# First layer's front reordered, second layer's routing cut into pieces inside the attention loop, and a new order behind the loop

### What is the reference?

```python
def ffn(x):                                   # on layernorm(x), N = 2048 tokens, E = 32 experts, G = 8 groups, K = 4
    shared = silu(x @ sg) * (x @ su) @ sd
    xn = l2norm(x)
    group_scores  = xn @ l2norm(group_centroids).T
    expert_scores = xn @ l2norm(expert_centroids).T + bias
    # the best 4 of 8 groups stay, then the best 4 experts; gates = softmax of their scores
    pos = cumsum(one_hot(flat_e))             # place of a token within its expert
    keep = pos < capacity                     # capacity = 320
    buf[e, pos] = x[token]                    # scatter of rows, 32 experts x 320 slots
    out_e = (silu(buf @ wg) * (buf @ wu)) @ wd
    return shared + sum over k of gate_k * keep_k * out_e[e_k, pos_k]

x = x + 0.5 * ffn(layernorm(x))
x = x + attention(layernorm(x))               # 16 heads, latent 64, causal softmax
x = x + 0.5 * ffn(layernorm(x))
```

### What does the change do?

Front: the zero fill of the expert buffer goes in 8 DMAs in place of 4, and starts when an eighth of the zeros is written; the third and fourth part of x, and the weights, are loaded behind it. VectorE's zeros for the attention move behind the routing of the first four tiles, and so does the second half's last part of the layer norm; the counts of the first four tiles are asked for earlier.

Second layer, first half: only the scores stay between the batches; groups, experts and the one-hot table go as two pieces each (four tiles a piece) into steps of the loop's second batch. The slots come later among the row items (index 17 in place of 2).

Second layer, second half: the pieces for the six late tiles are placed up to four steps earlier, and 16 in place of 12 of their scatters are placed within the loop's steps. Behind the loop the last attention unit's projection and the routing of the last two tiles go ahead of most of the shared expert.

```diff
-S_STAT, S_ROWS, S_TURN, S_SCORE = FIRST[V_LAST - 1] - 2, FIRST[V_LAST - 1], FIRST[V_LAST - 1] + 1, FIRST[V_LAST] - 1
-S_GROUP, S_EXP, S_HOT, S_GATE, S_COUNT = [FIRST[V_LAST] + k for k in (1, 3, 4, 4, 6)]
+S_STAT, S_ROWS, S_TURN, S_SCORE = [O_STEPS[0] + k for k in (14, 16, 17, 27)]
+S_GROUP, S_EXP, S_HOT, S_GATE, S_COUNT = [O_STEPS[0] + k for k in (29, 31, 33, 33, 35)]
+B_GROUP, B_EXP, B_HOT = [tuple(HALF + k for k in pair) for pair in ((1, 4), (7, 9), (11, 14))]
+B_GATE = HALF + 11
-SCAT_LAST = list(range(S_COUNT + 3, len(STEPS) + 5))
+SCAT_LAST = list(range(S_COUNT + 2, len(STEPS) + 5))
...
-        items.insert(2, ("C", L1))
+        items.insert(17, ("C", L1))
...
-            for h in range(1, 4):
+            x_in_part(1)
+            zt = Kz[0][:].rearrange("p h t -> p (h t)").bitcast(F32)
+            xb_flat = xbuf.rearrange("(p c) d -> p (c d)", p=P)
+            sp.wait_ge(s_zero, 1)
+            for k in range(FILLS):
+                sp.dma_start(xb_flat[:, k * ZROW:(k + 1) * ZROW], zt[:, 0:ZROW]).then_inc(s_fill, 16)
+            for h in range(2, 4):
                 x_in_part(h)
             sp.wait_ge(s_zero, 2)
+            sp.wait_ge(s_ones, 2)
...
-            zero_k(0, s_zero)
+            zero_k(0, s_zero, 0, ZROW)
+            zero_k(0, s_zero, ZROW, HG * T)
...
+            def attention_zeros():
+                nc.vector.memset(rden[0][:], 1.0).then_inc(s_ones, 1)
+                nc.vector.memset(M[:], 0.0)
+                for k in range(4):
+                    nc.vector.memset(Qx[k % 2][:].bitcast(F32)[:, k // 2 * 512:k // 2 * 512 + 512], 0.0)
+                link(nc.vector.memset(mxp[:], -3.0e38))
...
+            ln_first()                       # VectorE, the front of the first layer
+            for step in route_steps:
+                step(0)
+            ln_rows(0, 0, 1, *LN_FIRST[1])
+            attention_zeros()
+            for h in (2, 3):
+                dve.wait_ge(s_x[h], 16)
+            ln_stats(1, 0, HT)
+            ln_spread(1, None, 0, HT)
+            route_scores(1)
+            ln_rows(1, 1, None, 0, HT)
+            for step in route_steps[1:]:
+                step(1)
+            for step in route_steps:
+                step(2)
...
-            for step in route_steps[:-1]:    # VectorE, between the batches
-                step(L1)
+            route_scores(L1)
...
+                    for at, step in ((B_GROUP, route_groups), (B_EXP, route_experts), (B_HOT, route_hot)):
+                        if N in at:          # VectorE, in the loop
+                            step(L1, at.index(N))
...
             def last_part():                 # VectorE, behind the loop
                 last_norms()
-                hidden_rows(1, 0)
                 for k in LAST_ROWS[0:2]:
                     row_item(k)
                 last_stats(1)
                 ln_rows(5, 1, 1, *LN_LAST[1])
-                for k in LAST_ROWS[2:4]:
-                    row_item(k)
+                row_item(LAST_ROWS[2])
+                hidden_rows(1, 0)
+                row_item(LAST_ROWS[3])
                 for step in (route_groups, route_experts, route_hot):
                     step(5)
+                row_item(LAST_ROWS[4])
                 hidden_rows(1, 1)
-                row_item(LAST_ROWS[4])
...
             def last_part():                 # TensorE, behind the loop
-                gate_up_rows(1, 0)
-                pe.wait_ge(row_done, two[0] - 1)
                 pe.wait_ge(norm_done, U_LAST)
-                out_early(two[0])
+                for k in two:
+                    pe.wait_ge(row_done, k - 1)
+                    out_early(k)
                 replicate()
-                pe.wait_ge(row_done, two[1] - 1)
-                out_early(two[1])
+                gate_up_half(1, 0, 0)
                 pe.wait_ge(last_norm, 1)
                 for k in two:
                     out_late(k)
-                gate_up_rows(1, 1)
+                gate_up_half(1, 0, 1)
                 for k in LAST_ROWS[2:4]:
                     row_item(k)
+                gate_up_rows(1, 1)
                 down_rows(1, 0)
```

More of the change, by code:

```diff
@@ L82 @@
 LN_TURN = {0: 0, 1: 1, 2: 2, 4: 3, 5: 4}
+FILLS = 8
+ZROW = SLOTS * DX // P // FILLS
 TC = 256
@@ L347, in program @@
         s_zero1 = sem("s_zero1")
+        s_ones = sem("s_ones")
         s_fill = sem("s_fill")
@@ L559, in _ @@
                     sp.wait_ge(s_zero1, 1)
-                    sp.wait_ge(s_fill, 64)
+                    sp.wait_ge(s_fill, 16 * FILLS)
                     sp.wait_ge(s_filly, 32)
@@ L600, in _, with zero_k @@
         def _(pool):
-            def zero_k(k, done):
-                nc.gpsimd.memset(Kz[k][:].rearrange("p h t -> p (h t)").bitcast(F32), 0.0).then_inc(done, 1)
-            zero_k(0, s_zero)
+            def zero_k(k, done, a, b):
+                nc.gpsimd.memset(Kz[k][:].rearrange("p h t -> p (h t)").bitcast(F32)[:, a:b], 0.0).then_inc(done, 1)
+            zero_k(0, s_zero, 0, ZROW)
+            zero_k(0, s_zero, ZROW, HG * T)
             def scatter(L, H, lo, hi):
-                pool.wait_ge(s_fill, 16 * 4)
+                pool.wait_ge(s_fill, 16 * FILLS)
                 for t in range(lo, hi):
@@ L666, in _ @@
             scatter(0, 1, 0, HT)
-            zero_k(1, s_zero1)
+            zero_k(1, s_zero1, 0, HG * T)
             results(0)
@@ L682, in load_table @@
             def load_table(function):
-                nc.scalar.activation(table[:, n_tables[0]:n_tables[0] + 1], cst[0:1, C_ONE:C_ONE + 1], function)
+                nc.scalar.activation(table[:, n_tables[0] % 16:n_tables[0] % 16 + 1], cst[0:1, C_ONE:C_ONE + 1], function)
                 n_tables[0] += 1
@@ L725, in last_part @@
             def last_part():
+                ln_std_dev(5, 1)
+                load_table(ACT.Silu)
                 silu_rows(1, 0)
-                ln_std_dev(5, 1)
-                silu_rows(1, 1)
                 gates(5)
                 load_table(ACT.Silu)
-                for q in (2, 3):
+                for q in range(1, 4):
                     silu_rows(1, q)
@@ L813, in heads @@
                             high_part(k)
-                    if N == FIRST[V_ROUTE] + 1:
+                    if N == B_GATE:
                         gates(L1)
@@ L827, in heads @@
                     unit_out(step, b)
[L829 to L838, removed]
+            ln_std_dev(0, 0)
+            centroid_norm()
+            ln_scaled(0, 0, (0,))
+            ln_std_dev(0, 1)
+            gates(0)
+            ln_scaled(0, 0, (1,))
+            ln_std_dev(1)
+            ln_scaled(1, 1)
+            gates(1)
+            gates(2)
             shared(0)
@@ L879, in _ @@
             tt, ts, stt = nc.vector.tensor_tensor, nc.vector.tensor_scalar, nc.vector.scalar_tensor_tensor
[L880 to L885, removed]
+            nc.vector.memset(wcw, 0.0).then_inc(s_ones, 1)
             nc.vector.memset(xn[:, :, D:DX], 0.0)
@@ L962, in ln_first @@
                 ln_spread(0, 0, *LN_FIRST[0])
+                centroid_squares()
                 ln_rows(0, 0, 0, *LN_FIRST[0])
-                centroid_squares()
+                centroids()
                 dve.wait_ge(s_x[1], 16)
                 ln_stats(0, *LN_FIRST[1])
-                centroids()
+                dve.wait_ge(s_ct, 1)
+                nc.vector.tensor_copy(cenT[:], PS[:, 6, 0:G + E]).then_inc(s_ctc, 1)
                 ln_spread(0, 1, *LN_FIRST[1])
                 halves()
-                ln_rows(0, 0, 1, *LN_FIRST[1])
-                dve.wait_ge(s_ct, 1)
-                nc.vector.tensor_copy(cenT[:], PS[:, 6, 0:G + E]).then_inc(s_ctc, 1)
             def route_scores(f):
@@ L986, in route_scores, with part_of, route_groups @@
                     .then_inc(sc_read if f <= L1 else row_done, 1)
-            def route_groups(f):
+            def part_of(f, part):
                 H, a, b = ROUTES[f]
+                return (H, a, b) if part is None else (H, a + (b - a) // 2 * part, a + (b - a) // 2 * (part + 1))
+            def route_groups(f, part=None):
+                H, a, b = part_of(f, part)
                 n = b - a
@@ L1013, in route_groups, with route_experts @@
                 link(tt(mkf, mkf, pnf, ALU.add))
-            def route_experts(f):
-                H, a, b = ROUTES[f]
+            def route_experts(f, part=None):
+                H, a, b = part_of(f, part)
                 n = b - a
@@ L1021, in route_experts @@
                 link(ins)
-                tt(gd[:, H, a:b], v8[:, a:b, 0:K], v8[:, a:b, 0:1].broadcast_to([P, n, K]), ALU.subtract).then_inc(gd_ready, 1)
+                ins = tt(gd[:, H, a:b], v8[:, a:b, 0:K], v8[:, a:b, 0:1].broadcast_to([P, n, K]), ALU.subtract)
+                if part != 0:
+                    ins.then_inc(gd_ready, 1)
                 for t in range(a, b):
@@ L1026, in route_experts, with route_hot @@
                 link(nc.vector.tensor_copy(eif[:, a:b], i8[:, a:b, 0:K]))
```

(26 more changed lines are left out.)

### Where does the old version spend its time?

One profiled execution on the slowest core, in us unless ns is written; L12 is line 12 of the kernel. 1 busy time (PEld: TensorE's weight loads), 2 busy tenths in 40 slices (PEclk: granted clock), 3 DMA queues, 4 the chain that ended last, 5 costly groups with the idle time before them and its releaser, 6 DMA issues.

```text
span 1014.5 us, 16251 instructions
## 1 busy us (share of the span) xinstructions
PE 868.1 (86%) x5039; PEld 720.4 (71%) x5039; DVE 579.4 (57%) x1677; ACT 410.1 (40%) x809; POOL 331.4 (33%) x326
## 2 busy tenths in 40 slices
PE   2359499993689899999999699999999996999984
PEld 2255388883368788888894478989888863788873
DVE  8743155553567776665752666667537734455544
ACT  2101133331335466555643355656535451333323
POOL 1777466665000001010010001761100065366660
PEclk9999699997799999999999699999999998999996
DMA  8920355653540020224011002320012021456636
GB/s 336 318 77 26 98 159 172 193 169 102 166 125 17 16 52 22 67 80 115 23 50 23 0 11 70 107 68 23 22 42 53 12 69 53 138 165 175 192 91 209
DMA packets 97475, 99.09 MB, mean 98 GB/s; under 512 B 15225, under 2 KB 82699, under 8 KB 96646
## 3 DMA queue, kind: packets, MB, share of 16 engines
q1 hardware_dynamic: 88198, 85.98, 29.0%
q0 software_dynamic: 9216, 12.33, 3.9%
HBM read 58.62 MB, written 38.60 MB: 96 GB/s over the span
## 4 chain that ended last, share of the span: by engine, by line
PE 66%; DVE 13%; POOL 8%; issue 7%; DMA 3%; SPq 1%; ACT 1%; POOLq 0%; DVEq 0%; ACTq 0%
PE PS L1618 20%; PE PS L1507 8%; PE PS L1496 7%; PE PS L1576 7%; POOL xbuf L617 7%; PE PS L1497 7%; PE PS L1601 6%; DVE mxp L1188 3%; PE PS L1515 2%; PE PS L1473 2%; PE PS L1638 2%; DVE xs L1170 1%; PE PS L1604 1%; PE PS L1579 1%; DMA yg<-ybuf 1%
## 5 line engine op out<-in xcount | busy, mean ns | idle before, releaser
L1618 PE MATMUL PS<-pT,area_v 128*128 128x256 f32 (+1 forms) x1280 | 303.6, 360 | 0.0
L1188 DVE TENSOR_REDUCE mxp<-PS 128x2 f32<-128x512 f32 (+1 forms) x320 | 196.9, 630 | 124.3 <-PE PS L1576 67.1
L824 ACT ACTIVATE pT<-PS 128x512 f32<-128x512 f32 (+1 forms) x320 | 176.7, 554 | 214.6 <-PE PS L1604 114.2
L1618 PEld LDWEIGHTS PS<-pT,area_v 128*128 128x128 f32 x1280 | 212.3, 193 | 14.0
L647 POOL TENSOR_TENSOR area_o<-area_o,rden 128x512 f32<-128x512 f32 x31 | 39.5, 1275 | 471.3 <-DMA rden<-den 471.3
L661 POOL DMA_INDIRECT ybuf<-area_o,yidx x160 | 155.4, 971 | 111.9 <-issue 41.4
L1576 PE MATMUL PS<-Kz,Qx 128*128 128x256 f32 (+1 forms) x640 | 168.1, 355 | 14.2 <-DVE mxp L1188 11.1
L617 POOL DMA_INDIRECT xbuf<-xn,sidx x128 | 125.7, 982 | 76.8 <-issue 60.8
L1601 PE MATMUL PS<-Qx,Kz 128*128 128x256 f32 (+1 forms) x640 | 143.1, 306 | 3.3 <-ACT pT L824 2.1
L1576 PEld LDWEIGHTS PS<-Kz,Qx 128*128 128x128 f32 x640 | 113.7, 196 | 34.6 <-DVE mxp L1188 14.4
L1137 DVE TENSOR_TENSOR area_o<-area_v,PS 128x320 f32<-128x320 f32 x128 | 62.5, 488 | 91.5 <-ACT area_v L754 90.4
(11 more groups left out here) (185 smaller groups left out, 886.7 us busy)
## 6 DMA issues: line engine op xcount, KB each, us to landing
area_v<-xbuf SPq DMA_DIRECT2D x32, 340.0 KB, 3.6
area_v<-in_L_ffn_wg_dram SPq DMA_DIRECT2D x32, 256.0 KB
area_v<-in_L_ffn_wu_dram SPq DMA_DIRECT2D x32, 256.0 KB
area_v<-in_L_ffn_wd_dram SPq DMA_DIRECT2D x64, 128.0 KB
rden<-den SPq DMA_DIRECT2D x248, 32.0 KB
yg<-ybuf SPq DMA_DIRECT2D x24, 256.0 KB, 4.3
qkbuf<-stage SPq DMA_DIRECT2D x24, 256.0 KB, 3.8
xbuf<-Kz SPq DMA_DIRECT2D x4, 1360.0 KB, 12.6
```

The lines of the kernel that those rows point to most:

```text
L824: nc.scalar.activation(pT[:, N % 4, 0:w], PS[:, 2 + N % 2, 0:w], ACT.Exp).then_inc(exp_done, 1)
L1188: nc.vector.tensor_reduce(mxp[:, i, c, 2 * hp:2 * hp + 2], PS[:, k % 2, 0:2 * w].rearrange("p (h w) -> p h w", h=2), AX.X, ALU.max).then_i ...
L1618: ins = mm(PS[:, pv_bank(U, a), (p + 1) * TC - w:(p + 1) * TC], value_and_ones(j, h), pT[:, N % 4, a * w:(a + 1) * w], start=(N in UNIT_FI ...
```

### What were the times without the change?

| what | value |
|---|---|
| median of 3 runs | 1015.04 us (1014.76 to 1016.56) |
| profiled execution, its own time | 1016.3 us |
| span of the profile | 1014.5 us |
| PE (TensorE matmul) busy | 868.1 us, 86% |
| DVE (VectorE) busy | 579.4 us, 57% |
| ACT (ScalarE) busy | 410.1 us, 40% |
| POOL (GpSimd) busy | 331.4 us, 33% |
| chain that ended last, by engine | PE 66%, DVE 13%, POOL 8%, issue 7%, DMA 3% |
| chain that ended last, GpSimd's scatter (L617) | 7% |

### Faster or slower?

The kernel now needs 1.3% less time.

The changed kernel takes 1002.49 us (median of 6 runs, 1000.73 to 1004.68) beside 1015.63 us of the kernel before (6 runs, 1014.76 to 1017.08). The ratio is 0.987, 95% interval 0.9853 to 0.9888, so 13.1 us are gone. The profiled execution took 1005.96 us, with a span of 1004.1 us, 10.4 us less than the span of before: it is the slowest of this kernel's eight executions.

What follows compares the result with a forecast made beforehand. It took three places as bounds: GpSimd's scatters in the front, VectorE's routing between the batches, GpSimd's scatters behind the loop. Gains of 4.4, 4.5 and 4.5 us sum to 13.4: 1015.0 to 1001.6, say 1002 us, range 995 to 1009.

Steps and rivals of the forecast that it cites:

- one term: Front: some 2.5 us of the second half's layer norm leaves VectorE's order ahead of the first scores.
- The feared stall: Front: second four tiles' slots, expected near 42 us as the sixteenth scatter ends, arrive late, so the front gains nothing.
- the idle of 7.58 us: Between the batches: TensorE's idle while VectorE routes eight tiles in one go; claimed to go, 7.58 us.
- a clock that rises sooner: Between the batches: a gain of 1 us, within that part's 4.5 us.
- I give back 4 us: Second batch's loop: cost of six routing pieces, about 12.7 us, in 14 steps with about 0.55 us VectorE slack each.
- the failed step: Behind the loop: GpSimd limits; four more scatters ahead of the last scaling save 5.1 us, 4.5 us after hold-ups.
- The hold-up in the loop: Late in the loop: the piece at step 29 holds up the last unit's row maxima; no separate size given.
- The strongest way to a slower kernel: Whole kernel: all pieces stall TensorE in full and the front gains nothing, about 1020 us; chance of slower 0.04.

### Why the total came out, and which terms did not

**Main cause.** The kernel became 13.1 us faster because three waits on the chain that sets the end became shorter, and because TensorE does less of its work behind two of them at 1.2 GHz. One part alone took off 3.9 us (front), 3.3 us (routing between the batches put into the loop) and 5.4 us (earlier scatters and new order at the end); the sum, 12.5 us before rounding, is the 13.1 us of the whole within the intervals of the runs.

**Front: right mechanism, one term named and sized wrongly.** The prediction said that GpSimd's 64 gapless scatters set the start of the experts, that the first one waits for VectorE's slot table, and that the new order brings this 4.4 us forward. The table came 4.0 us earlier (21.64 beside 25.65 us), the last scatter 4.3 us, the experts 4.2 us, and the front alone took off 3.9 us. The layer norm that left VectorE's order ahead of the first scores is not the second half's, as the prediction and the description of the change say, but that of the first half's second four tiles, and it took 1.8 us in the trace of before (12.00 to 13.79 us), not 2.5. The feared stall did not come: the second four tiles' table was written at 42.28 us, and the scatter that needs it started at 43.45 us without an extra gap.

**Between the batches: right mechanism, sizes off.** The prediction took away the idle of 7.58 us, gave back 4 us for the pieces and added 1 us for a clock that rises sooner, for which it names no row, in all 4.5 us. The part alone took off 3.3 us (1.4 to 4.4 by its interval). The idle did not go but fell to 1.82 us, which is 5.8 us. The clock gave more than 1 us: with this part alone TensorE's work at 1.2 GHz around the idle, 9.4 us before, shrank to 3.6 us, which at half of the difference is an estimated 2.9 us. These two errors nearly cancel, which is luck. The part's profiled execution was 10.5 us ahead early in the second batch, 1.9 us of this only because the slots now come later, and 5.3 us ahead by the 191st of 320 softmax exponentials. The visible losses are waits of 0.75 and 1.1 us behind the pieces and of 2.5 us behind the moved slots, where the kernel before waited 1.5 us. These two executions thus lose about 3.3 us and keep 5.3, but the medians keep only 3.3, so single executions do not size the terms. The prediction's own numbers point to "I give back 4 us" as the mis-sized term: 12.7 us of pieces against 14 steps with 0.55 us of slack each leave 5.0 us, and with them the sum would be 3.6 us. That this is the whole of the miss is argued, not shown.

**End: the failed step.** The prediction said that GpSimd is the limit behind the loop, that four more scatters ahead of the last scaling save 5.1 us, that the last two tiles' slots come barely in time, and that the piece that picks the groups, at step 29, holds up the last unit's row maxima, for 4.5 us in all. With this part alone the last scatter came 3.5 us earlier and the experts only 3.0 us, since the last eight scatters then waited 1.36 us for their slots and the experts for the shared expert. The part still gained 5.4 us, as the experts now began at 2.4 GHz: the first transposes took 0.77 in place of 1.30 us. The prediction had no term for that, so it is luck that 5.4 us came near its 4.5. The clock's worth was shown separately: with seven idle-filling products ahead of the experts of the kernel before, the start stayed bound by the scattered rows, and the time fell by 2.6 us (ratio 0.9972, 0.9962 to 0.9982). So about half of the end's gain is the clock. In the kernel before, TensorE's work in the 7.5 us from the experts' start ran at a granted 0.52, behind a wait of 7.54 us. The Trainium skill, TensorE: Matmul & The Clock Gate, section "HAM oscillation — how this bites in real kernels", says that a long wait for a DMA can throttle TensorE again, so that the work behind it starts at the low clock; the trace agrees.

The hold-up in the loop was real but not the one named. The groups' piece ran behind the last row maxima (from 795.56 us, the maxima until 793.60). The loop lost 1.4 us to a wait of 0.55 us for a row maximum ahead of the late scores, to a longer wait for the last maxima's table (1.04 in place of 0.68 us), and to a longer wait for the one-hot table (1.41 in place of 0.90 us).

**New order behind the loop: no gain by itself.** Put alone into the kernel before it measured a ratio of 0.9999 (0.9984 to 1.0013). Whether the earlier pieces and scatters gain their 5.4 us without it was not tried.

**The strongest way to a slower kernel** assumed that all pieces stall TensorE in full, and that the front gains nothing. Neither happened. That the sum of 13.4 us came out at 13.1 is in part luck, as errors cancelled: the end gave 0.9 us more than its term, the middle 1.2 us and the front 0.5 us less, and the whole was 0.6 us more than its parts.

In the profiled executions with the new front, 1.2 us (front alone) and 1.9 us (changed kernel) of its gain were gone again behind the first layer's experts. About 1 us of each is TensorE's clock: the experts ran 7.4 and 7.1 us of work at 1.2 GHz before it rose, in place of 5.3. The rest in the changed kernel goes with a longer wait of VectorE for the rows gathered behind the experts (2.45 in place of 1.26 us). The median with the front alone shows no lasting loss. What stays open is whether the new front makes the clock rise later there, or whether these two executions did so by chance.

### What carries over to other kernels?

When a wait ahead of a long run of matmuls is shortened or filled, count two terms: the wait, and the stretch behind it that TensorE ran at 1.2 GHz. An estimate of the second is half of that stretch's busy time (5.9 us here, so 2.9 us; filling the wait took off 2.6 us). Work taken out of an idle between two stages and put into a loop comes back in part: cost the pieces one by one against the waits they can cause, and look further on in the loop, as the difference soon behind the idle (10.5 us here) can be twice what stays (5.3 us sixteen exponentials later). A queue of equal steps on a slow engine (64 scatters of 1.28 us) is worth starting early only until the next thing bounds the end; here the shared expert took over after 3 us.

### What did the runs show of the hardware that was not expected?

**One kernel's executions differ with the granted clock.** Of eight executions of the changed kernel the spans ran from 998.9 to 1004.1 us, with mean granted clocks from 0.964 (998.9 and 999.1 us) to 0.958 (1004.1 us), roughly in step. The profiled execution was the longest, so its differences by event add up to 10.4 and not to 13.1 us.

**Two small VectorE instructions ended with GpSimd's product.** In the changed kernel one tensor_scalar on VectorE took 1.01 us where its neighbour of the same shape took 0.17. The timeline of DVE after, and that of POOL:

```profile
606.68 1.01 DVE L1072 TENSOR_SCALAR over<-pos 128x32 f32<-128x32 f32 x1
607.61 0.17 DVE L1073 TENSOR_SCALAR keep<-pos 128x32 f32<-128x32 f32 x1
```

```profile
606.39 1.26 POOL L657 TENSOR_TENSOR area_o<-area_o,rden 128x512 f32<-128x512 f32 x1 [10.90 <-DMA rden<-den]
```

It ended at 607.69 us, 0.04 us behind GpSimd's product (607.65). With only the routing between the batches put into the loop, another small instruction, a copy, took 1.14 us where one of its shape took 0.18 in the changed kernel, and ended the same 0.04 us behind one (610.65 and 610.61 us). Each lengthened the chain of VectorE instructions to the slots, on which TensorE waited, by about 0.9 us. The Trainium skill, SBUF — State Buffer, section "Who interferes with whom", says that copies and tensor_scalar on VectorE can need a pair of ports that GpSimd also uses, and that the later one then waits for the whole instruction; the trace agrees in both places.
